# Three reorderings in a two-layer attention and expert kernel: the first projection's queues, the read of the expert numbers, the start of the weight pieces

## What was changed

In the lists of the first projection's pipeline, ScalarE's high stands behind gain_and_shift and squares instead of ahead of them, and VectorE's low and norm stand behind ln_low and sums. In the experts of both layers TensorE reads the numbers of the first two tiles' experts behind the first turn instead of ahead of it. Layer 0's weight pieces are split at tiles 4 to 27 instead of 2 to 25.

```diff
@@ attention0, ScalarE @@
-            pipeline([(high, 3, 0), (gain_and_shift, 0, 2), (squares, 1, 2), (parts_out, 4, 0),
+            pipeline([(gain_and_shift, 0, 2), (squares, 1, 2), (high, 3, 0), (parts_out, 4, 0),
                       (lambda l: l in pieces_head and weight_high(pieces_head[l]), 1, 0),
                       (lambda l: l >= TB - 2 and exponentials(l - TB + 2), 4, 0)])
@@ attention0, VectorE @@
-            pipeline([(center, -1, 2), (low, 3, 0), (norm, 2, 0), (ln_low, 0, 2), (sums, 1, 0),
+            pipeline([(center, -1, 2), (ln_low, 0, 2), (sums, 1, 0), (low, 3, 0), (norm, 2, 0),
                       (lambda l: l in pieces_head and weight_low(pieces_head[l]), 1, 0)])
@@ experts @@
-    FIRST_PIECE = 2
+    FIRST_PIECE = 4
@@ experts, TensorE @@
-            e = {i: expert_of(pe, i) for i in range(2)}
             turn(0)
+            e = {i: expert_of(pe, i) for i in range(2)}
             up(0, e[0])
```

More of the change, by code:

```diff
@@ L1612, in down @@
                 last.then_inc(dn_done, 1)
+            turn(0)
             e = {i: expert_of(pe, i) for i in range(2)}
-            turn(0)
             up(0, e[0])
```

## The computation

```python
x = x + _L0_xattn_ref(ctx_768, _layernorm(x), mask, ...)   # here x is the context, ctx_768 the latents
x = x + _L0_ffn_ref(_layernorm(x), router_w, w1, b1, w2, b2)
x = x + _L1_xattn_ref(_layernorm(x), ctx_768, ...)
x = x + _L1_ffn_ref(_layernorm(x), gate_w, w1, w2, w3)

# in the attention of layer 0
q, k, v = ln @ Wq.T, ..., ...             # 4 heads of 64
qn = rmsnorm(q, qn_g) * SCALE             # x / norm(x) * gamma, over the 64 of a head
kn = rmsnorm(k, kn_g)
out = softmax(qn @ kn.T, masked) @ v @ Wo.T + bo

# experts, both layers: 8 experts, the 2 best of each token
h = relu(x @ w1[e] + b1[e]);  y = h @ w2[e] + b2[e]                # layer 0, 1024 hidden
g = silu(x @ w1[e]) * (x @ w2[e]);  y = g @ w3[e]                  # layer 1, 512 hidden
x = x + sum over the token's two experts of share * y
```

## The kernel as it stood

| | |
|---|---|
| time, median of 3 runs | 1593.15 us (1586.82 to 1596.11) |
| profiled execution: time | 1584.84 us |
| profiled execution: span | 1583.1 us |
| granted TensorE clock, mean | 0.924 |
| TensorE busy | 1420.4 us (90%) |
| VectorE busy | 1034.7 us (65%) |
| ScalarE busy | 834.4 us (53%) |
| GpSimd busy | 681.2 us (43%) |

### Profiler output for the unedited kernel

How to read it: one execution, slowest core, us unless ns; L and a number is a source line. 1 busy time by engine, 2 the same in 40 slices (tenths; PEclk the granted TensorE clock), 3 DMA queues, 4 the chain that set the end, 5 groups by cost and what they waited for, 6 DMA issues and landing times. The chain is left out here.

```text
span 1583.1 us, 36874 instructions
## 1 busy us (share of the span) xinstructions
PE 1420.4 (90%) x12810; PEld 1050.3 (66%) x12810; DVE 1034.7 (65%) x1997; ACT 834.4 (53%) x1545; POOL 681.2 (43%) x525
## 2 busy tenths in 40 slices
PE   6689999999975799999999988999978499999996
PEld 2333333333355689898889966777757399989885
DVE  6678889888878545555644428888959655444443
ACT  2678888887743255656645524667744032222221
POOL 3521222221111245545445425777742156556654
PEclk9999999999965699999999996999995599999998
DMA  5322343241247365678764433000016273456653
GB/s 165 123 95 80 107 131 109 81 133 55 81 150 251 122 201 150 155 217 240 224 178 109 102 74 103 29 0 28 28 52 227 79 224 66 89 120 155 152 126 56
DMA packets 118946, 192.62 MB, mean 122 GB/s; under 512 B 19248, under 2 KB 76900, under 8 KB 118500
## 3 DMA queue, kind: packets, MB, share of 16 engines
q1 hardware_dynamic: 88727, 149.71, 28.3%
q0 software_dynamic: 27264, 37.82, 13.7%
q10 hardware_dynamic: 2791, 2.84, 0.6%
HBM read 123.11 MB, written 67.23 MB: 120 GB/s over the span
## 5 line engine op out<-in xcount | busy, mean ns | idle before, releaser
L1595 PE MATMUL e_ph<-e_zTt,weights_a 128*128 128x256 f16 x2688 | 307.3, 275 | 5.1 <-issue 3.2
L1595 PEld LDWEIGHTS e_ph<-e_zTt,weights_a 128*128 x2688 | 264.8, 99 | 38.7 <-issue 5.9
L1649 ACT ACTIVATE e_h<-e_ph,e_b 128x256 f32<-128x256 f32 (+1 forms) x344 | 128.1, 435 | 154.4 <-PE e_ph L1595 154.3
L1545 POOL DMA_INDIRECT token_rows<-e_ysb,slot_token x71 | 122.6, 1727 | 183.9 <-DVE e_ysb L1728 142.3
L1609 PE MATMUL e_pyt<-weights_b,e_hh 128*128 x1136 | 194.6, 273 | 2.6 <-issue 1.2
L1535 POOL DMA_INDIRECT gathered<-token_parts,slot_token x138 | 143.6, 1041 | 57.7 <-issue 45.1
L1711 DVE TENSOR_TENSOR e_hl<-e_h,e_hh 128x512 f16<-128x512 f32 x142 | 94.3, 689 | 105.1 <-ACT e_hh L1660 104.5
L680 PE MATMUL middle_banks<-probs,v 128*64 128x512 f32 (+1 forms) x576 | 153.2, 615 | 8.7 <-ACT raw_o L811 7.9
L1545 POOL DMA_INDIRECT out_dram<-e_ysb,slot_token x71 | 113.1, 1593 | 109.5 <-DVE e_ysb L1731 68.3
L935 DVE TENSOR_TENSOR acc<-acc,probs 128x1024 f32<-128x1024 f32 (+1 forms) x112 | 138.6, 1237 | 27.8 <-ACT probs L804 25.1
L1609 PE MATMUL e_pyt<-weights_b,e_hl 128*128 x568 | 154.9, 273 | 0.0
(11 more groups left out here) (269 smaller groups left out, 2875.0 us busy)
## 6 DMA issues: line engine op xcount, KB each, us to landing
x_sb<-weight_parts SPq DMA_DIRECT2D x30, 1024.0 KB, 6.6
weight_parts<-w_split SPq DMA_DIRECT2D x32, 512.0 KB, 3.4
weights_a<-weight_parts SPq DMA_DIRECT2D x16, 1024.0 KB, 7.5
x_sb<-in_u SPq DMA_DIRECT2D x24, 512.0 KB, 5.1
weight_parts<-x_sb SPq DMA_DIRECT2D x24, 512.0 KB
w_raw<-in_w1T SPq DMA_DIRECT2D x16, 512.0 KB, 4.8
w_raw<-in_w2T SPq DMA_DIRECT2D x16, 512.0 KB, 4.8
weights_b<-weight_parts SPq DMA_DIRECT2D x8, 1024.0 KB, 9.3
```

Source lines behind the costliest of these rows:

```text
L1545: pool.indirect_dma_start(g.rows[layer], at, ysb[:, s, c, :], None, compute_op=ALU.add).then_inc(sto[s], 16)
L1595: last = pe.matmul(out[:, f, :], weights_up(i, e, wp, k, per[i] * q + f), zTs[:, s, 2 * zp + k, 0:cols[i] * P], start=(n == 0), stop=(n == 5))
L1649: last = act.activation(parted(hidden(h32, n), i)[:, f, :], parted(ph[:, bank_of(i, q)], i)[:, f, :], ACT.Relu, bias=b1[:, bass.ds(e, 1), ...
```

## Expected

The prediction took three separate places, each bounded by waiting, so every microsecond removed moves all that follows forward. 5.5 + 3 + 1 = 9.5 us, from 1593.15 to 1583.5 us, range 1576 to 1590.

## Timing with the edit

New time over old: 0.9908, so faster.

| | before | after |
|---|---|---|
| time, median | 1593.15 us | 1577.63 us (1571.13 to 1585.58, 7 runs) |
| profiled execution: time, span | 1584.84, 1583.1 us | 1575.84, 1574.1 us |
| granted TensorE clock, mean | 0.924 | 0.919 |

The ratio is 0.9908 (95% interval 0.9880 to 0.9936): 14.7 us faster, 10.2 to 19.1, of 1593.15.

A forecast was written before the change was run, and what follows sets the result against it.

The forecast's parts named there:

- The first projection: Projection loop's turns: about 3.4 us instead of 4.13, the root running beside the next tile's sums; 5.5 us taken.
- the first product, forecast nearly 2 us later: First projection: its first product comes nearly 2 us later, behind the next tile's sums.
- strongest way to the other side: First projection: high behind squares closes an equally long loop, turns stay 4.13 us, piece's wait returns; about 1595 us.
- The weight pieces: Layer 0's experts: first piece two tiles later finds its load in, removing TensorE's 3.16 us stand; 3 us taken.
- The expert numbers: Start of both layers' experts: reads behind the first turn overlap VectorE's copy; 1 us taken for both layers.
- a late gather: Start of the experts: exception under which reads behind the turn would not overlap VectorE's copy; no size given.
- The sum: Whole kernel: 5.5 + 3 + 1 = 9.5 us gained, from 1593.15 to 1583.5 us.

## Review

### Why the forecast time held, and which term was off

The change takes out three separate waits, and the largest, the root (GpSimd's power -1/2) in the first projection's loop, is the main cause of the outcome: the stretch from VectorE's first centring to ScalarE's first exponential fell from 43.52 to 38.20 us. The kernel went from 1593.15 to 1577.63 us, ratio 0.9908 (0.9880 to 0.9936). The ranking of the three is by stretches of the traces; the times of the three parts alone cannot rank them, as each one's interval reaches to no change at all.

**The first projection** was forecast to gain 5.5 us, with turns (the distance between two roots) of about 3.4 us instead of 4.13, because VectorE's sums of the next tile would run while GpSimd takes the root. The stretch is 5.3 us shorter, and most turns without a weight piece are 3.0 to 3.2 us; the estimate of 3.4 was a little long. The seven turns together fell from 30.69 to 24.53 us; the first product, forecast nearly 2 us later, came 1.5 us later after the first centring. With the root replaced by a copy of 0.2 to 0.6 us and no reordering, the stretch was 39.78 us and two of five turns without a piece were 3.11 us: it was the root's time in the main, while waits of 0.8 to 1.1 us for ScalarE kept the other three at 3.8 to 4.0 us. Over all traces with the root in place the stretch took 42.76, 43.52 and 44.07 us with both lists old and 38.20 and 39.49 us with both new. With both lists alone changed the kernel was 3.8 us faster (ratio 0.9976, 0.9949 to 1.0003); the trace shows 4.0 to 4.6 us less in the stretch and none of it lost in the attention loop behind it.

Both lists were needed. With VectorE's list alone most turns were 4.87 us and the kernel's time did not differ (1.0014, 0.9990 to 1.0038); with ScalarE's alone they were 5.74 to 7.63 us past the first and the kernel was 16.7 us slower. The prediction's strongest way to the other side was a loop over VectorE and high, ScalarE's rounding of a tile's product, once high stands behind squares that wait for the projection. That loop exists, and it is the other half of the change that breaks it.

The queues explain why each half alone closes a loop. With ScalarE's list alone changed, VectorE stood 4.43 us for a high that was not ready, with all its other work behind; with VectorE's alone ScalarE stood 2.34 us for a product. The Trainium skill, "PSUM — Partial Sum Buffer", section "Engine vs sequencer instructions", says that the queues of ScalarE, VectorE and GpSimd are strict first-in, first-out; the trace agrees.

**The weight pieces**, layer 1's weights that are split during layer 0's tiles, were forecast to give 3 us, because TensorE stood for the load of the first piece, which two tiles later would be in. TensorE's wait of 3.16 us is gone and no other above 0.6 us stands in its place. From the first up product to the last down product of layer 0's experts it takes 2.1 us less after the change (396.59 instead of 398.72) and 3.5 us less with the pieces moved alone, and that kernel was 3.5 us faster (ratio 0.9978, 0.9956 to 1.0000).

**The expert numbers** are the term that was mis-sized: 1 us was taken for both layers, with a late gather as the reason for caution. With the reads moved alone, the way from the routing's last instruction to the first up product fell by 1.65 us in layer 0 and 1.29 us in layer 1, 2.94 us together, and the kernel was 4.8 us faster (ratio 0.9970, 0.9938 to 1.0002); the up product's only wait is then VectorE's copy. The 1.39 us on the chain of the kernel before was the price of one layer, and it could have been taken in full, twice.

**The sum** was 9.5 us, with 1583.5 us forecast. In the traces of the kernels before and after, the three stretches fell by 5.3 + 2.1 + 3.0 = 10.4 us; the three parts measured alone were 3.8 + 3.5 + 4.8 = 12.1 us faster. Both lie in the whole's interval of 10.2 to 19.1 us; 9.5 lies just below it. That the whole is more than the sum of its parts is not shown: each part alone is uncertain by 3.5 to 5 us. Single traces also carry differences that no part explains. The two spans differ by 9.0 us only, as the start, which the change does not touch, took 3.6 us longer in the trace after. From the first exponential to the end of the last output product the kernel after took 1.9 us less than before, while the one with both lists alone took 0.3 us less. What makes up the rest of the 14.7 us between the medians stays open.

### What to carry to other kernels

In a software pipeline over in-order queues, a slow operation on a helper engine costs nothing if the consumer's engine has another tile's work queued between what feeds it and what uses it; look for the idle time in front of the consumer (0.93 us in a turn here), then follow the loop through every engine, since moving the work on one engine alone can close a longer loop through the other's list. A queue's first load of a new stream should be awaited where it has landed by then: one in-order wait of 12 us for it stopped TensorE for 3 us, and two tiles later it was free. What is read at a stage's start but not needed by its first instruction belongs behind that instruction.

### What the runs showed of the hardware

The same code at the start runs at different speeds from run to run. The first 40 us of the kernel before and of the one with both lists alone, where the instructions are the same (window, busy us of TensorE, its weight loads, VectorE, ScalarE, GpSimd, then the granted clock, DMA share and GB/s):

```profile
0.00:40.00 40.00, 25.14 (x96) 9.70 (x96) 24.31 (x75) 10.36 (x20) 14.77 (x17) 0.91 0.54 163
```

```profile
0.00:40.00 40.00, 34.92 (x76) 10.76 (x76) 20.86 (x65) 9.29 (x18) 12.35 (x17) 0.67 0.54 163
```

In the second the granted clock was 1.00 until 13.3 us and then 0.50, which is 1.2 GHz, until 54.2 us; in the first it was 1.00 until 33.1 us and 0.50 until 46.8 us. The first centring came at 46.30 instead of 40.91 us. In four of the eight traces the clock first fell at 31 to 33 us and the first centring came at 40.7 to 41.0 us; in the other four, the one after the change among them, it fell at 12 to 16 us and the first centring came at 44.5 to 46.3 us. Spans of single traces can't be compared without taking this out. The Trainium skill, "TensorE: Matmul & The Clock Gate", section "What's actually happening", says that the number of slow matmuls at a kernel's start varies between runs of one kernel; the traces agree that the start varies, by up to 5 us, though here it is the first fall from the full level that comes earlier or later.

A wait of TensorE can cost more than itself: in the run with the reads moved alone, where the 3.2 us wait for the weight piece still stood, the 48 products behind it took 7.08 us instead of 5.40, with a granted clock of 0.76 from 575 to 582 us. With VectorE's list alone changed it was 7.08 us again, behind a wait of 3.47 us. It need not be: in the other four traces with the pieces in their old place the 48 products took 5.41 us behind waits of 2.92 to 3.28 us, and in the kernel before the clock there was 1.00.

The root takes 1.74 us where it starts alone, 2.02 us where it starts while VectorE's low (the second half of a product's split) runs, and 2.55 or 2.72 us where it starts with a weight piece's split. The Trainium skill, "SBUF — State Buffer", section "Who interferes with whom", says that a VectorE operation with both inputs in SBUF contends with GpSimd's reads; the trace agrees on the root's side, while a low that started beside a running root took 0.69 us, as it does alone. VectorE can be the one that is held: in the kernel after, a low that started 0.26 us into GpSimd's addition to x took 1.00 us.

```profile
79.17 1.00 DVE L921 TENSOR_TENSOR hl<-qk,hl 128x512 f16<-128x512 f32 x1 [0.68 <-ACT hl L777]
...
78.91 0.71 POOL L873 TENSOR_TENSOR x_sb<-x_sb,bo_row 128x256 f32<-128x256 f32 x1
```
